# A gated cross-attention and mixture-of-experts block: another order of work on four engines, without the products on zeros

**Profile.** One profiled execution on the slowest core, in us unless ns is written; L12 is line 12 of the kernel. 1 busy time (PEld: TensorE's weight loads), 2 busy tenths in 40 slices (PEclk: granted clock), 3 DMA queues, 4 the chain that ended last, 5 costly groups with the idle time before them and its releaser, 6 DMA issues.

```text
span 132.9 us, 4393 instructions
## 1 busy us (share of the span) xinstructions
PE 123.2 (93%) x1512; PEld 105.7 (80%) x1512; DVE 112.7 (85%) x365; ACT 97.3 (73%) x278; POOL 93.8 (71%) x218
## 2 busy tenths in 40 slices
PE   6997789997999999999999999998999999999972
PEld 6985657776697979797988979796978878889862
DVE  3099899999898989898989989898999999977851
ACT  2369999969698797969696969697686969655620
POOL 1056336989788787898786869998658787888520
PEclk9999999999999999999999999999999999999999
DMA  4996010000002010201011010102000000000010
GB/s 113 252 395 250 5 39 2 7 0 5 0 2 59 5 59 5 59 7 51 11 26 39 20 44 0 59 7 62 0 25 0 22 5 0 20 25 20 2 39 20
DMA packets 5637, 5.86 MB, mean 44 GB/s; under 512 B 624, under 2 KB 4848, under 8 KB 5616
## 3 DMA queue, kind: packets, MB, share of 16 engines
q1 hardware_dynamic: 5040, 5.05, 12.3%
q10 hardware_dynamic: 576, 0.53, 1.3%
HBM read 4.54 MB, written 1.05 MB: 42 GB/s over the span
## 4 chain that ended last, share of the span: by engine, by line
PE 35%; DVE 24%; ACT 23%; issue 9%; DMA 5%; ACTq 1%; DVEq 0%
PE ps_o L831 7%; DVE sg L590 6%; ACT hT L376 6%; ACT pT L351 5%; DMA cb<-consts_b 5%; ACT th L366 5%; PE ps_o L760 4%; ACT probs L345 4%; DVE row_max L523 3%; DVE probs L530 3%; PE ps_g L779 3%; PE ps_s L745 3%; PE ps_g L783 3%; PE ps_qkv L706 3%; PE ps_g L785 2%
## 5 line engine op out<-in xcount | busy, mean ns | idle before, releaser
L247 POOL TENSOR_TENSOR hw<-hu,rw 128x256 f32<-128x256 f32 (+1 forms) x31 | 22.2, 726 | 7.6 <-DVE hu L597 6.5
L258 POOL TENSOR_TENSOR km<-kT,ca 128x512 f32<-128x512 f32 x15 | 15.7, 1046 | 11.6 <-ACT kT L320 11.6
L345 ACT ACTIVATE probs<-probs,rstd 128x512 f32<-128x512 f32 x32 | 21.8, 717 | 0.3 <-DVE probs L530 0.2
L831 PE MATMUL ps_o<-we,hT 128*128 128x128 f32 x160 | 20.6, 276 | 0.6 <-ACT hT L376 0.6
L831 PEld LDWEIGHTS ps_o<-we,hT 128*128 128x128 f32 x160 | 19.9, 191 | 0.9 <-issue 0.9
L530 DVE TENSOR_TENSOR probs<-ps_s,row_max 128x512 f32<-128x512 f32 x32 | 20.4, 668 | 0.1
L523 DVE TENSOR_REDUCE row_max<-ps_s 128x16 f32<-128x1024 f32 x16 | 19.3, 1209 | 0.3 <-PE ps_s L728 0.3
L590 DVE SCALAR_TENSOR_TENSOR sg<-th,ps_g 128x384 f32<-128x384 f32 (+1 forms) x30 | 14.3, 478 | 6.0 <-ACT th L366 5.7
L745 PE MATMUL ps_s<-cb,probs 128*128 128x128 f32 x104 | 15.5, 274 | 1.0 <-ACT probs L345 1.0
L366 ACT ACTIVATE th<-ps_g 128x384 f32<-128x384 f32 (+1 forms) x30 | 13.6, 453 | 3.8 <-PE ps_g L785 3.1
L351 ACT COPY pT<-ps_s 128x512 f32<-128x512 f32 x26 | 15.5, 596 | 1.2 <-PE ps_s L745 0.2
(11 more groups left out here) (121 smaller groups left out, 318.2 us busy)
## 6 DMA issues: line engine op xcount, KB each, us to landing
ctx<-ctx_x SPq DMA_DIRECT2D x13, 128.0 KB, 2.3
out<-x_all SPq DMA_DIRECT2D x16, 64.0 KB, 1.5
x_all<-x SPq DMA_DIRECT2D x2, 384.0 KB, 7.6
we<-w_ffn SPq DMA_DIRECT2D x1, 576.0 KB, 7.8
we<-w_ffn SPq DMA_DIRECT2D x1, 388.0 KB, 6.2
ctx<-ctx_x ACTq DMA_DIRECT2D x3, 128.0 KB, 5.5
ca<-consts_a SPq DMA_DIRECT2D x1, 258.0 KB, 3.2
x_all<-x SPq DMA_DIRECT2D x1, 256.0 KB, 5.3
```

Of the source, the lines that this page charges most:

```text
L247: eng.tensor_tensor(hw[:, part[f]].rearrange("p (e f) -> p e f", f=FE), hu[:, part[f]].rearrange("p (e f) -> p e f", f=FE), rw[:, e0:e1].r ...
L345: act.activation(half, half, ACT.Exp, scale=rstd1[:, t:t + 1]).then_inc(probs_ready[c], 1)
L831: mm = pe.matmul(Y2, hT[:, c, :], we[:, E_D + P * c:E_D + P * (c + 1)], start=(c == 0), stop=(c == CHUNKS - 1))
```

**Old kernel.**

- median of 3 runs: 134.74 us (134.68 to 135.13)
- the profiled execution: 134.72 us, span 132.9 us
- TensorE busy, share of the span: 123.2 us, 93%
- TensorE weight loads: 105.7 us, 80%
- VectorE: 112.7 us, 85%
- ScalarE: 97.3 us, 73%
- GpSimd: 93.8 us, 71%
- granted TensorE clock: 0.998 of full

**Reference program.**

```python
def reference(x, ctx, g_xattn, g_ffn, w_q, w_k, w_v, w_o, Wr, Wg, Wu, Wd, Sg, Su, Sd, expert_bias):
    # attention: 16 heads of 8; 64 queries and 64 keys per sequence
    q, k, v = layernorm(x) @ w_q.T, ctx @ w_k.T, ctx @ w_v.T
    attn = softmax(einsum('bqhd,bkhd->bhqk', q, k) * 8 ** -0.5)
    x = x + tanh(g_xattn[0]) * (einsum('bhqk,bkhd->bqhd', attn, v) @ w_o.T)
    # experts: 8 of 64 features, the best 2 per row; a shared one of 128
    xf = layernorm(x)
    top_v, top_i = top_k(xf @ Wr + expert_bias, 2)
    rw = zeros.at[rows, top_i].set(softmax(top_v))
    h = silu(xf @ Wg) * (xf @ Wu)
    out = einsum('te,ted->td', rw, h @ Wd) + silu(xf @ Sg) * (xf @ Su) @ Sd
    return x + tanh(g_ffn[0]) * out
```

**Change tried.** No step is changed, and none of the steps on data is added or taken away. The lists of TensorE, VectorE, ScalarE and GpSimd are put into another order. In the middle loop the weighted values of tile s stand at the end of stage s, directly ahead of the next scores (they stood in the next stage, behind the scores and the turned second norm), and `down` stands ahead of the first gate. VectorE finishes the second gate half, its product with up and the turn of the values within the stage, ahead of the next maximum. ScalarE copies the values one tile earlier, has one tanh between the two exponentials, and copies the two halves of the products at different places, the second half at the end. The three calls of `keep_warm` among the steps on data (five, three and two products on zeros) are gone; the ones ahead of the first projections stay. Start and end have new orders as well.

```diff
 # ScalarE, middle loop
             for s in range(4, 13):
                 second_norm(s - 3)
-                copy_values(s)
                 copy_second_norm(s - 3)
                 copy_keys(s + 1)
                 copy_queries(s + 1)
+                copy_values(s + 1)
+                exponentials(s, 0)
                 tanh(s - 3, 0)
-                exponentials(s, 0)
                 exponentials(s, 1)
+                copy_products(s - 4, 0)
+                copy_probs(s, 0)
                 top_ratio(s - 3)
-                copy_probs(s, 0)
-                copy_products(s - 4, 0)
-                copy_products(s - 4, 1)
                 copy_probs(s, 1)
                 tanh(s - 3, 1)
+                copy_products(s - 4, 1)
 # GpSimd, middle loop
             for s in range(4, 13):
-                router_weights(s - 4)
-                weigh(pool, s - 4, 0)
-                weigh(pool, s - 4, 1)
                 masked_keys(pool, s + 1)
                 second_inverse_root(s - 2)
                 top_share(s - 3)
                 top_picks(s - 3)
+                router_weights(s - 3)
+                weigh(pool, s - 3, 0)
+                weigh(pool, s - 3, 1)
 # VectorE, middle loop
             for s in range(4, 13):
-                gated(s - 4, 1)
-                second_stats(s - 2)
                 maximum(s)
                 second_norm_rest(s - 3)
-                gated_up(s - 4, 1)
-                values_turned(s - 1)
                 shift(s, 0)
                 shift(s, 1)
                 inverse_denominators(s - 1)
-                second_mean(s - 2)
-                router_logits(s - 3)
                 divided_values(s - 1)
-                router_max(s - 3)
+                if s >= 5:
+                    second_residual(s - 5)
+                router_logits(s - 3)
+                attention_output(s - 1)
                 if s + 4 < n_tiles:
                     tile_mean(s + 4)
-                attention_output(s - 1)
                 gated(s - 3, 0)
-                if s >= 5:
-                    second_residual(s - 5)
-                router_index(s - 3)
+                router_max(s - 3)
                 gated_up(s - 3, 0)
                 if s + 5 < n_tiles:
                     tile_stats(s + 5)
                 first_residual(s - 1)
+                second_stats(s - 1)
+                router_index(s - 3)
+                gated(s - 3, 1)
+                second_mean(s - 1)
+                gated_up(s - 3, 1)
+                values_turned(s)
 # TensorE, from the first projections
-            projections(0); projections(1); scores(0); projections(2); keep_warm(5, ps_o); scores(1)
-            probs_transposed(0, 0); probs_transposed(0, 1); keep_warm(3, ps_o); weighted_values(0); scores(2)
...
+            projections(0); projections(1); scores(0); projections(2); scores(1); probs_transposed(0, 0)
+            probs_transposed(0, 1); weighted_values(0); scores(2); probs_transposed(1, 0); probs_transposed(1, 1)
...
             for s in range(4, 13):
                 scores(s)
                 second_norm_transposed(s - 3)
-                weighted_values(s - 1)
                 projections(s + 1)
+                if s >= 5:
+                    down(s - 5)
                 gate(s - 3, 0)
                 up(s - 3, 0)
-                if s >= 5:
-                    down(s - 5)
+                products_transposed(s - 4, 0)
                 probs_transposed(s, 0)
-                products_transposed(s - 4, 0)
                 products_transposed(s - 4, 1)
+                output_projection(s - 1)
                 probs_transposed(s, 1)
-                output_projection(s - 1)
                 gate(s - 3, 1)
                 up(s - 3, 1)
+                weighted_values(s)
...
-            up(14, 1); second_norm_transposed(15); pe.wait_ge(pT_copied[1], n_tiles); keep_warm(2, s_banks[1])
...
```

More of the change, by code:

```diff
@@ L377, in copy_products @@
                          hT_bank(f).rearrange("p (c t) -> p c t", t=P)).then_inc(hT_copied[f], 1)
[L379 to L385, removed]
+            copy_keys(0); copy_queries(0); copy_values(0); copy_keys(1); copy_queries(1); copy_keys(2)
+            copy_queries(2); copy_values(1); exponentials(0, 0); exponentials(0, 1); gate_factors()
+            copy_probs(0, 0); copy_probs(0, 1); round_weights(0); exponentials(1, 0); exponentials(1, 1)
+            copy_values(2); copy_probs(1, 0); copy_probs(1, 1); copy_keys(3); round_weights(1); copy_queries(3)
+            exponentials(2, 0); exponentials(2, 1); copy_values(3); copy_probs(2, 0); second_norm(0)
+            copy_probs(2, 1); copy_second_norm(0); exponentials(3, 0); copy_keys(4); exponentials(3, 1); tanh(0, 0)
+            copy_probs(3, 0); copy_probs(3, 1); top_ratio(0); copy_queries(4); tanh(0, 1); copy_values(4)
             for s in range(4, 13):
                 second_norm(s - 3)
-                copy_values(s)
                 copy_second_norm(s - 3)
@@ L391, in _ @@
                 copy_queries(s + 1)
+                copy_values(s + 1)
+                exponentials(s, 0)
                 tanh(s - 3, 0)
-                exponentials(s, 0)
                 exponentials(s, 1)
+                copy_products(s - 4, 0)
+                copy_probs(s, 0)
                 top_ratio(s - 3)
-                copy_probs(s, 0)
-                copy_products(s - 4, 0)
-                copy_products(s - 4, 1)
                 copy_probs(s, 1)
                 tanh(s - 3, 1)
-            second_norm(10); copy_values(13); copy_second_norm(10); copy_keys(14); copy_queries(14); tanh(10, 0)
@@ L402, in _ @@
[L402 to L410, removed]
+                copy_products(s - 4, 1)
+            second_norm(10); copy_second_norm(10); copy_keys(14); exponentials(13, 0); tanh(10, 0)
@@ new lines, in _ @@
+            exponentials(13, 1); copy_probs(13, 0); second_norm(11); tanh(10, 1); copy_products(9, 0)
+            copy_probs(13, 1); top_ratio(10); copy_products(9, 1); copy_queries(14); copy_second_norm(11)
+            copy_values(14); second_norm(12); tanh(11, 0); copy_keys(15); exponentials(14, 0); exponentials(14, 1)
+            top_ratio(11); copy_queries(15); copy_probs(14, 0); tanh(11, 1); copy_probs(14, 1); copy_products(10, 0)
+            copy_products(10, 1); copy_second_norm(12); copy_values(15); tanh(12, 0); second_norm(13)
@@ L411, in _ @@
+            exponentials(15, 0); top_ratio(12); tanh(12, 1); exponentials(15, 1); copy_second_norm(13)
+            copy_probs(15, 0); copy_probs(15, 1); tanh(13, 0); copy_products(11, 0); copy_products(11, 1)
+            top_ratio(13); tanh(13, 1); second_norm(14); copy_products(12, 0); copy_second_norm(14); tanh(14, 0)
+            copy_products(12, 1); tanh(14, 1); top_ratio(14); second_norm(15); copy_second_norm(15)
             copy_products(13, 0); copy_products(13, 1); tanh(15, 0); tanh(15, 1); top_ratio(15)
@@ L472, in _ @@
             masked_keys(pool, 1); first_inverse_roots(0); masked_keys(pool, 2); split_weights(0)
-            masked_keys(pool, 3); second_inverse_root(0); first_inverse_roots(1); split_weights(1)
-            masked_keys(pool, 4); second_inverse_root(1); top_share(0); top_picks(0)
+            masked_keys(pool, 3); second_inverse_root(0); split_weights(1); masked_keys(pool, 4)
+            second_inverse_root(1); top_share(0); first_inverse_roots(1); top_picks(0); router_weights(0)
+            weigh(pool, 0, 0); weigh(pool, 0, 1)
             for s in range(4, 13):
-                router_weights(s - 4)
-                weigh(pool, s - 4, 0)
-                weigh(pool, s - 4, 1)
                 masked_keys(pool, s + 1)
@@ L482, in _ @@
                 top_picks(s - 3)
+                router_weights(s - 3)
+                weigh(pool, s - 3, 0)
+                weigh(pool, s - 3, 1)
                 if s % ROOTS == ROOTS - 1:
                     first_inverse_roots((s + 1) // ROOTS)
[L485 to L492, removed]
+            second_inverse_root(11); masked_keys(pool, 14); top_share(10); second_inverse_root(12); top_picks(10)
+            router_weights(10); weigh(pool, 10, 0); weigh(pool, 10, 1); masked_keys(pool, 15); top_share(11)
+            top_picks(11); router_weights(11); second_inverse_root(13); weigh(pool, 11, 0); weigh(pool, 11, 1)
+            top_share(12); top_picks(12); router_weights(12); weigh(pool, 12, 0); weigh(pool, 12, 1)
+            second_inverse_root(14); top_share(13); top_picks(13); router_weights(13); weigh(pool, 13, 0)
+            second_inverse_root(15); weigh(pool, 13, 1); top_share(14); top_picks(14); router_weights(14)
+            weigh(pool, 14, 0); weigh(pool, 14, 1); weigh(pool, 15, 1)
         @block.vector
@@ L631, in _ @@
             dve.wait_ge(consts_in[0], 16)
[L632 to L640, removed]
+            masked_keys(dve, 0); first_stats(); maximum(0); shift(0, 0); shift(0, 1); tile_stats(4); maximum(1)
```

(97 more changed lines are left out.)

**After the run.** Slower: a run takes 2.6% more time than it did.

The kernel after takes 138.31 us (median; 137.62 to 139.12) where the kernel before takes 134.88 us: a ratio of 1.0256, 95% interval 1.0182 to 1.033. It is slower by 3.4 us. Of its four runs two show a granted clock of 0.998 and 1.00 and take 137.62 and 137.71 us, two show 0.975 and take 139.12 and 138.91 us. The profiled execution is the first of them, 137.62 us with a span of 135.8 us, so its rows hold 2.9 us of the loss.

The account below looks back on a forecast made before the run. TensorE, busy 7.02 of 7.10 us a stage, was taken to bound the middle. Saving 0.17 us in each of nine stages gives 1.5 us, so 134.74 - 1.5 gives 133.2 us, range 131.4 to 135.8 us.

Parts of the forecast that it names:

- Taking the products on zeros away should neither save nor cost time so long as the clock stays up: Waits near the start: the products ran inside waits, six records taking 0.83 us, so removal was put at no time.
- TensorE bounds the middle: Middle stages: TensorE busy 7.02 of 7.10 us at full clock, its work unchanged, so only its waits can be saved.
- The shrinking of the loop of waits: Middle loop: 0.86 us of VectorE work leaves, a 0.43 us tanh enters; net 0.48 us a stage, taken at 0.17 us.
- the strongest way to slower: Middle loop: next scores wait for ScalarE's last copy; if 0.2 us later, nine stages cost 1.8 us, giving 136.5 us.
- Start and end were counted as nothing: Start and end of the kernel: reshuffled, given no gain or loss, only a wider range.

**Why the prediction was wrong.**

Forecast were 133.2 us and a gain of 1.5 us; measured were 138.31 us and a loss of 3.4 us.

**The main cause was not in the prediction: GpSimd's inverse roots, left behind three steps that the change had pulled forward.** The prediction's sum has terms for the lists of TensorE, VectorE and ScalarE and none for GpSimd's, which the change reorders too; what it would do was put at nothing without a reason. GpSimd computes the inverse roots of the first norm for four tiles at once, in every fourth stage, and ScalarE's exponentials use them as a scale. They used to stand ahead of the router weights and the two weighings (1.64 us on GpSimd), now behind them. The first exponentials of tiles 8 and 12 stood up to 1.2 us for them; these two stages took 8.2 us, the others 7.1 to 7.2 us. With the roots alone put ahead again the kernel took 136.14 us, 2.2 us less, and no exponential waited for them. With the roots alone made late in the old order the time went from 134.97 to 136.99 us. GpSimd was busy for 71% of the span and had room on average; what counted was the place of one step that comes in every fourth stage.

**"Taking the products on zeros away should neither save nor cost time so long as the clock stays up": the condition failed.** In two of the four runs of the change the granted clock was 0.975, and these were 1.2 to 1.5 us longer than the two that kept it. With only the products taken out of the old order, six of ten runs had a granted clock of 0.973 to 0.975 and took 136.37 to 136.88 us, the other four 134.97 to 135.38 us. In the profiled one of the six TensorE had stood idle for 1.84 us ahead of the scores of tile 1, and the clock was at 0.50 from 12.5 until about 19 us. In the new order with the roots ahead, putting the products back took the median from 136.14 to 135.55 us and the spread from 1.3 to 0.3 us. That they cost nothing while the clock is up was read rightly; that the clock hangs on them was given no price. The Trainium skill, "TensorE: Matmul & The Clock Gate", "What's actually happening", says that the low rate is the default and that activity lifts it; the profiled run agrees in that its clock came back at about 19 us, after TensorE had been busy for 2.00 of 2.00 us (16 to 18 us).

**"TensorE bounds the middle": not borne out.** It rested on TensorE being busy for 7.02 of 7.10 us. In the new order, with the roots ahead and the products back, two of its passes were left out of every middle stage, 0.35 us of work: the stage stayed at 7.09 us, the time at 135.59 beside 135.55 us, the busy time fell by 0.07 us only, and TensorE stood 0.40 us for VectorE's shifts instead. So its work was not the only bound there; for the old order no run shows it. The Trainium skill, "Perfetto Trace Analysis", "Identifying the Most-Contended Engine", says that a matmul's busy share is no good measure of how near the engine is to its peak, because pipelined instructions look smaller in the trace. That it is no good measure these rows bear out; but here the busy time made TensorE look fuller than it was.

**The shrinking of the loop of waits, 0.48 us a stage by its sum and taken at 0.17 us: failed, because a term was missing.** The loop runs from the scores over maximum, shifts, exponentials and copies of the probabilities to the next scores. The two VectorE operations left it as foreseen: from the scores to the shifts an ordinary stage after takes 0.66 us less than the stage before. The tanh came in between the exponentials, but a copy of products left the place between the copies of the probabilities: from the first exponential to the second copy it is 2.79 beside 2.78 us. What the sum did not have is that the weighted values (0.62 us on TensorE) were moved ahead of the next scores: from the start of the second copy to the scores it is 0.68 us more (1.35 beside 0.67 us). That cancels the gain; a stage takes 7.10 us as before. This is read from the trace; no run took the weighted values out of the loop alone.

**The path named as the strongest way to slower, scores that wait for the copy of the second half of the products, did not come about, but lay close by.** In an ordinary stage that copy ended at 56.05 us and the scores began at 56.26 us, behind the weighted values. Without these the scores could thus have begun some 0.2 us earlier at most, an estimate from these two times.

**Start and end were counted as nothing.** With roots and products put right, 0.58 us of loss remain (135.55 beside 134.97 us). The trace of that kernel puts some 0.3 us of it in the start: the scores of tile 4 come 0.91 us later, with 0.58 us of weighted values now ahead of them. There tile 3's projections moved behind an output projection that waited 0.53 us for VectorE, whose division of the values took 1.17 us beside GpSimd's split of the weights. The rest, some 0.3 us, lies behind the scores of the last tile, which come 0.31 us later while the span is 0.6 us longer. Neither was isolated by a run.

**What to carry to other kernels.**

When steps are moved forward on an engine with time to spare, look for what stands behind them in its list, above all a step that comes only every few rounds: its delay shows in single stages, so compare stage lengths one by one and not a mean. Count into a ring of waits also the steps that the change moves into it, and test a bound by leaving work out: here TensorE was busy for 98% of a stage, and with less work the stage stayed as long. Products on zeros in a wait may be what keeps the clock, and without them look at several runs and their granted clock, not at one.

**What was not expected of the hardware.**

An operation of VectorE with two inputs in SBUF lasted until GpSimd's operation beside it had ended. The division of the values takes 0.29 us as a rule. With the ratio of the two best logits moved behind the copies of the probabilities it took 0.76 us, when it started inside the 1.04 us of GpSimd's masked keys. In the kernel after it took 1.18 us beside the split of the weights (from 14.94 us, the split from 14.13 to 15.97 us). Each time it ended 0.15 us after GpSimd's operation. The Trainium skill, "SBUF — State Buffer", "SBUF: two separate sides", says that GpSimd and a VectorE operation with two SBUF inputs use one shared pair of ports, held for a whole instruction, with the other blocked until it ends; these rows agree. So a step of 0.20 us moved on ScalarE cost 3.3 us (138.81 beside 135.55 us); the trace puts it down to this meeting with GpSimd's masked keys.

The clock did not fall while TensorE was idle. In the profiled run of the old order without the products on zeros it was granted in full over 9.5 to 11.0 us, without a matmul, and it fell within the stretch from 11.0 to 12.5 us (0.88 on average), when matmuls ran again. Nor did the same wait always lose it: in the profiled run of the kernel after the scores of tile 1 stood 1.83 us, and the clock stayed at 0.998.
